# A gated recurrent attention on eight cores: sigmoid by exp and ln, split operands in the norms, and new orders

## The chip, the cores and the metric

The kernel runs on all 8 cores of one Trainium2 chip. Each core works by itself, on its own copy of the program and its own tokens; they exchange nothing. The metric is the device time of the slowest core, in microseconds (us). The engines of a core are PE (matrix products), DVE (vector), ACT (activations by table), POOL (general) and SP, which here only issues transfers. All data is float32; fp32r is the format of an operand that PE reads in one pass, where a plain fp32 product takes several.

## The reference

Two sequences of 1024 tokens with 128 features pass through eight layers of linear attention and a feed-forward part, and their result is gated by a mixture of 32 experts on the normalised input:

```python
xn = layernorm(x)                                   # eps 1e-5
s = xn
for i in range(8):
    r = s
    Q  = elu(einsum(s, Wq[i]) + bq[i]) + 1          # 16 heads x 64
    Kf = elu(einsum(s, Wk[i]) + bk[i]) + 1
    V  = einsum(s, Wv[i]) + bv[i]
    KV, sumK = sum(Kf * V, tokens), sum(Kf, tokens)
    att = Q * KV / (Q * sumK + 1e-6)
    s = layer_norm(gelu(att @ Wo[i] + bo[i]) + r)   # eps 1e-6, scale, bias
    r = s
    h = gelu(s @ W1[i] + b1[i])                     # 512 hidden
    s = layer_norm(gelu(h @ W2[i] + b2[i]) + r)
g = silu(moe(xn))     # softmax over 32, 4 of 8 groups, 4 experts, plus a shared one
out = x + s * g
```

Sums over tokens run over a whole sequence of 1024, so each core computes the state of its whole sequence and, in the last layer, only its own 256 tokens of query and output. The quotient Q / (Q * sumK + 1e-6) is written by both kernels with a function of ln: with c = sumK / 1e-6 it is (1 / sumK) * cphi / (1 + cphi), a sigmoid of ln(c * phi).

## The kernel before

The state lies features by tokens: 128 partitions, 1024 columns, in two halves a and b of 512. The 1024 projected features (16 heads x 64) are eight blocks of 128, numbered 0 to 7, and so a step has a name such as `k:3_b`: the key product of block 3, half b.

A projection of the state splits both operands in an upper fp32r part and the remainder, and PE sums three products in a PSUM bank (L647 to L649). Then, per block and half:

- key: ACT takes exp of it (`exp_k`, L769). In blocks 0, 1, 3, 5, 6 and 7 DVE clamps that at 1 (`clamp_k`, L935) and takes the larger of it and the projection plus 1, with a sum over tokens (`phi_k`, L943). In blocks 2 and 4 ACT also takes relu (L775) and DVE adds (L951).
- value: DVE multiplies with phi_k and sums (`kv`, L959).
- query: ACT takes exp (`exp_q`, L782), DVE cuts it at 1 as an integer of 2^24 steps (`curve_q`, L965; in the changed kernel `cut_q`), then the larger of it and the projection (`phi_q`, L971). ACT takes ln of that (L787) and, once sums over keys are known, tanh of half (ln phi + ln c) (L800). 
- from the sums of keys and values DVE makes a mean and scales the output weights with it (`scale_wo`, L1011), in two groups of four blocks; POOL sums the scaled weights (`wsum`, L857) for the constant half of the sigmoid, which goes in the bias of `gelu_y`.

Then come, for each half: eight output products (`out`, L668), gelu (L815), the sum with the state (`sum1`, L1055), a norm by two fp32 products with constant matrices (`centre`, L680, `average`, L686) with square, ln and exp(-0.5 ln) between them (L829, L834, L839), `norm1` and `mid` (L1071, L1077), four up products (L694) with gelu (`hidden`, L820), four down products (L701), gelu (L824), and a second norm, which ends in the two fp32r parts of the new state (`state_hi`, L1083, `state_lo`, L1087). 

The experts are computed meanwhile, in pairs, on the core's 256 tokens: `pair_up` (L712), tanh, sigmoid, silu, product, and a weight that PE spreads with a 32-row product (`pair_spread`, L726) and DVE multiplies in (L1041).

The weights of the next layer are split during a layer: DVE makes the upper parts (L1095, L1100) and the query's lower part (L1104), POOL the lower parts of key and value (L849).

The order of each engine's steps is written out by hand in tables (`PE_ORDER`, `ACT_ORDER`, `DVE_ORDER`, `POOL_ORDER`, and `..._LAST` for the last layer), a cycle that each layer repeats. A minus sign behind a step says that it belongs to the layer before. PE's fills go to PSUM banks by the table `BANK_STEPS`. Engines run their own list in order and wait by semaphores; ACT loads a table whenever the next function isn't in the loaded one (L756): exp and ln share one, tanh and gelu another.

## Time and profile before

| | us |
|---|---|
| median of 3 runs | 647.46 (647.22 to 680.93) |
| profiled execution, its own time | 647.09 |
| its span, slowest core | 645.4 |
| spans of the eight cores | 640.5 to 645.4 |
| PE busy, share of the span | 581.9 (90%) |
| ACT busy | 573.8 (89%) |
| DVE busy | 492.9 (76%) |
| POOL busy | 69.0 (11%) |

The difference between the profiled time and its span, 1.7 us, lies outside the first and last instruction. Busy times are unions of durations, and an instruction's duration includes its way through the engine: two that follow each other overlap by some 0.1 us on ACT and DVE and by 0.17 on PE. The start of one to the start of the next is what an instruction costs in a full engine. The numbers L... are lines of the kernel.

### The profile page before, as it was taken

Reading aid. Unit: us, or ns where it says so; the run is one execution under the profiler, and the core shown is the slowest. Engines: PE = TensorE matmul, PEld = TensorE weight load, DVE = VectorE, ACT = ScalarE, POOL = GpSimd, SP = SyncE. Lnnn points to the kernel's source line nnn. Section 1 sums busy time; section 2 is a strip of 40 time slices with the busy share of each in tenths; the row PEclk is TensorE's granted clock in tenths of the full one; section 3 lists DMA queues with packets and bytes.
Section 4 is the critical chain, followed back from the end, with each engine's and each line's share of the span. In section 5 each row is a group of like instructions: output and inputs, shape, how many; then the busy total and the mean of one; then the engine's idle time right before and its main releaser. Section 6 shows DMA issues by size and latency. Waiting matters only on the chain. (4 is left out here: it accounts for less than half of the span.)

```text
span 645.4 us, 7340 instructions; the slowest of 8 cores (640.5 to 645.4 us)
## 1 busy us (share of the span) xinstructions
PE 581.9 (90%) x1896; PEld 350.0 (54%) x1896; DVE 492.9 (76%) x1284; ACT 573.8 (89%) x853; POOL 69.0 (11%) x72
## 2 busy tenths in 40 slices
PE   0598899989999899998999989999899998999875
PEld 0476335765457644676446764467544675446654
DVE  6599875996669966699566995679956899557952
ACT  2489889999899998999889999899998999989665
POOL 5100120001200012000120001300013000130010
PEclk9999999999999999998999989999999999999999
DMA  6520102001120001200013000120001200010000
GB/s 182 160 104 0 33 21 94 17 1 33 50 68 16 1 33 49 83 1 1 33 49 82 3 0 34 50 82 2 1 33 58 73 2 1 31 72 33 1 1 9
DMA packets 14090, 25.66 MB, mean 40 GB/s; under 512 B 2112, under 2 KB 3552, under 8 KB 13792
## 3 DMA queue, kind: packets, MB, share of 16 engines
q1 hardware_dynamic: 12752, 23.21, 11.5%
q10 hardware_dynamic: 1296, 1.97, 1.0%
q8 instruction: 16, 0.26, 0.2%
q14 instruction: 26, 0.21, 0.1%
HBM read 25.04 MB, written 0.13 MB: 39 GB/s over the span
## 5 line engine op out<-in xcount | busy, mean ns | idle before, releaser
L756 ACT ACT_TABLE_LOAD x106 | 136.0, 1283 | 2.8 <-PEq L124 0.9
L668 PE MATMUL bank<-query,wo_scaled 128*128 128x512 f32 (+1 forms) x240 | 106.5, 582 | 5.2 <-DVE part_kv L959 3.2
L769 ACT ACTIVATE phi_k<-bank,table_f 128x512 f32<-128x512 f32 x128 | 85.3, 692 | 7.6 <-PE bank L649 4.9
L959 DVE CUSTOM_DVE_ANT_0 phi_k<-phi_k,bank 128x512 f32<-128x512 f32 x128 | 85.5, 683 | 0.0
L971 DVE SCALAR_TENSOR_TENSOR query<-bank,bias_q,query 128x512 f32<-128x512 f32 (+1 forms) x120 | 85.1, 727 | 0.1
L782 ACT ACTIVATE query<-bank,table_f 128x512 f32<-128x512 f32 (+1 forms) x120 | 79.2, 679 | 3.2 <-PE bank L649 2.2
L800 ACT ACTIVATE query<-query,half_ln_c 128x512 f32<-128x512 f32 (+1 forms) x120 | 74.9, 696 | 1.8 <-DVE half_ln_c L986 1.7
L787 ACT ACTIVATE query<-query 128x512 f32<-128x512 f32 (+1 forms) x120 | 71.8, 620 | 3.0 <-DVE query L971 2.9
L668 PEld LDWEIGHTS bank<-query,wo_scaled 128*128 128x128 f32 x240 | 44.5, 190 | 50.0 <-issue 36.7
L943 DVE SCALAR_TENSOR_TENSOR phi_k<-bank,bias_k,phi_k 128x512 f32<-128x512 f32 x96 | 71.0, 746 | 0.9
L647 PE MATMUL bank<-state_h,wq_h 128*128 128x512 f32 (+1 forms) x120 | 51.6, 430 | 17.7 <-DVE phi_k L943 17.1
L647 PE MATMUL bank<-state_h,wk_h 128*128 128x512 f32 x128 | 56.2, 439 | 9.0 <-PEq L124 6.3
L647 PE MATMUL bank<-state_h,wv_h 128*128 128x512 f32 x128 | 61.1, 477 | 1.5 <-DVE part_kv L959 0.7
L694 PE MATMUL bank<-mid,up 128*128 128x512 f32 (+1 forms) x120 | 56.0, 580 | 3.0 <-issue 2.2
L701 PE MATMUL bank<-hidden,ff 128*128 128x512 f32 (+1 forms) x120 | 56.8, 587 | 0.0
L857 POOL TENSOR_TENSOR wo_scaled_sum<-wo_scaled 128x512 f32<-128x512 f32 x8 | 10.9, 1359 | 412.5 <-DVE wo_scaled L1011 412.5
L648 PE MATMUL bank<-state_h,wv_l 128*128 128x512 f32 x128 | 52.8, 413 | 0.0
L649 PE MATMUL bank<-state_l,wv_h 128*128 128x512 f32 x128 | 52.7, 412 | 0.0
L648 PE MATMUL bank<-state_h,wk_l 128*128 128x512 f32 x128 | 50.8, 397 | 0.0
L649 PE MATMUL bank<-state_l,wk_h 128*128 128x512 f32 x128 | 50.8, 397 | 0.0
L965 DVE TENSOR_SCALAR query<-query 128x512 int32<-128x512 f32 (+1 forms) x120 | 48.3, 411 | 3.0 <-ACT query L782 3.0
L935 DVE TENSOR_SCALAR phi_k<-phi_k 128x512 f32<-128x512 f32 x96 | 39.8, 422 | 12.2 <-ACT phi_k L769 12.2
(165 smaller groups left out, 972.7 us busy)
## 6 DMA issues: line engine op xcount, KB each, us to landing
wo<-in_wo SPq DMA_DIRECT2D x16, 256.0 KB, 2.6
raw_k<-in_wqkv SPq DMA_DIRECT2D x14, 256.0 KB, 2.7
raw_v<-in_wqkv SPq DMA_DIRECT2D x14, 256.0 KB, 3.3
raw_q<-in_wqkv SPq DMA_DIRECT2D x14, 256.0 KB, 4.0
w<-in_w SPq DMA_DIRECT2D x1, 2176.0 KB, 18.7
ff<-in_ff SPq DMA_DIRECT2D x8, 256.0 KB, 2.6
up<-in_ff SPq DMA_DIRECT2D x7, 256.0 KB, 2.6
w<-in_w SPq DMA_DIRECT2D x1, 1088.0 KB, 4.9
```

Source lines behind the costliest of these rows:

```text
L647: pe.matmul(o, w_h[m][g][:, cols], state_h[:, at], start=True, stop=False)
L648: pe.matmul(o, w_l[m][g][:, cols], state_h[:, at], start=False, stop=False)
L649: pe.matmul(o, w_h[m][g][:, cols], state_l[:, at], start=False, stop=True).then_inc(ready, 1)
L668: pe.matmul(bank_of(kind, 0, h)[:, 0:n], wg[:, b, :], query[u % RING_Q][:, 0:n], start=(b == 0), stop=(b == CB - 1)).then_inc(out_done[h], 1)
L756: sc.preload_act_table_set(name)
L769: sc.activation(phi_k[u % RING_K][:, :], bank_of("k", b, h)[:, :], ACT.Exp, bias=table_f[:, layer, 1, b:b + 1]).then_inc(exp_k_done, 1)
L782: sc.activation(query[u % RING_Q][:, 0:n], bank_of("q", b, h)[:, 0:n], ACT.Exp, scale=1.0 / Q_STEPS, bias=table_f[:, layer, 0, b:b + 1]).t ...
L787: sc.activation(query[u % RING_Q][:, 0:n], query[u % RING_Q][:, 0:n], ACT.Ln, bias=Q_FLOOR)\
L800: sc.activation(query[u % RING_Q][:, 0:n], query[u % RING_Q][:, 0:n], ACT.Tanh, scale=0.5, bias=half_c[:, b:b + 1]).then_inc(tanh_done, 1)
L943: v.scalar_tensor_tensor(out=place[:, :], in0=bank_of("k", b, h)[:, :], scalar=bias_k1[:, layer, b:b + 1], in1=place[:, :], op0=ALU.add, o ...
L959: v.tensor_tensor_reduce(place[:, :], place[:, :], bank_of("v", b, h)[:, :], 1.0, 0.0, ALU.mult, ALU.add, part_kv[:, h, b:b + 1]).then_inc ...
L971: v.scalar_tensor_tensor(out=place, in0=bank_of("q", b, h)[:, 0:n], scalar=bias_q1[:, layer, b:b + 1], in1=place.bitcast(I32), op0=ALU.add ...
```

## The change

What it does, part by part:

1. The attention's sigmoid. ACT now computes ln(1 + c phi) with c as the scale of the activation (`ln_q`) and exp(-ln(1 + c phi)) (`inv_q`), both in the table of exp and ln. The output is 1 minus this, and the minus and the 1 go in the scaled weights and the bias. Tanh in the layer, `lnc` and `half` are gone.
2. Keys. The exponential is written as a saturating int32 in steps of 2^-31, so that 1 is the largest value; the clamp and the relu are gone and each block takes one `phi_k`. Key weights are scaled by 2^31 (POOL's `scale_k`), query weights by 2^24 on POOL too (`scale_q`), and their lower parts are made on POOL.
3. Norms. The sum and the square are split on DVE in an upper and a lower fp32r part (`upper`, `lower`, `sq_upper`, `sq_lower`), and each norm product is two matmuls of these instead of an fp32 one. 
4. Up product. `mid` is split (`mid_hi`, `mid_lo`) and so are the weights (`upper_up` on DVE, `split_up` on POOL): three matmuls instead of an fp32 one.
5. Opening. x comes features by tokens, its norm is computed as the others are, with no transposes; the expert weights load behind the first layer's. The output is stored features by tokens.
6. Experts. Their weights go to DRAM and come back spread over 64 rows each, three loads a layer, instead of `pair_spread`. The gate is ready before the last norm ends, and the end is a product and a sum.
7. New tables of orders and banks for all engines, three of each (first layer, cycle, last layer); PE's RING_Q is 18 instead of 20; the routing steps stand two at a time in the first two layers.

```diff
-                        sc.activation(query[u % RING_Q][:, 0:n], query[u % RING_Q][:, 0:n], ACT.Ln, bias=Q_FLOOR)\
-                            .then_inc(ln_phi_done, 1)
...
-                        sc.activation(query[u % RING_Q][:, 0:n], query[u % RING_Q][:, 0:n], ACT.Tanh, scale=0.5,
-                                      bias=half_c[:, b:b + 1]).then_inc(tanh_done, 1)
+                elif kind == "ln_q":
+                    sc.wait_ge(slope_done, 2 * layer + b // 4 + 1)
+                    sc.wait_ge(phi_q_done, u + 1)
+                    sc.activation(query[u % RING_Q][:, 0:n], query[u % RING_Q][:, 0:n], ACT.Ln, bias=1.0,
+                                  scale=slope[:, b:b + 1]).then_inc(ln_q_done, 1)
+                elif kind == "inv_q":
+                    sc.wait_ge(ln_q_done, u + 1)
+                    sc.activation(query[u % RING_Q][:, 0:n], query[u % RING_Q][:, 0:n], ACT.Exp, scale=-1.0)\
+                        .then_inc(inv_q_done, 1)
...
-                        v.tensor_scalar(phi_k[u % RING_K][:, :], phi_k[u % RING_K][:, :], 1.0, None, ALU.min)\
-                            .then_inc(clamp_done, 1)
...
+                    sc.activation(phi_k[u % RING_K][:, :].bitcast(I32), bank_of("k", b, h)[:, :], ACT.Exp,
+                                  scale=1.0 / K_STEPS, bias=bias_ke[:, layer, b:b + 1]).then_inc(exp_k_done, 1)
...
-                        pe.matmul(bank_of(kind, None, h)[:, 0:width(layer)], centre[:, :], y[:, at], start=True, stop=True)\
-                            .then_inc(centred[k][h], 1)
+                        pe.matmul(o, centre[:, :], part_h[:, at], start=True, stop=False)
+                        pe.matmul(o, centre[:, :], part_l[:, at], start=False, stop=True).then_inc(centred[h], 1)
...
-                        pe.matmul(bank_of(kind, b, h)[:, 0:width(layer)], up[:, cols], mid[:, at], start=True, stop=True)\
-                            .then_inc(up_ready[h], 1)
+                    pe.matmul(o, up_h[:, cols], part_h[:, at], start=True, stop=False)
+                    pe.matmul(o, up_l[:, cols], part_h[:, at], start=False, stop=False)
+                    pe.matmul(o, up_h[:, cols], part_l[:, at], start=False, stop=True).then_inc(up_ready[h], 1)
...
+                elif kind in ("upper1", "upper2"):
+                    k = int(kind[-1]) - 1
+                    v.wait_ge(sum_done[k][h], layer + 1)
+                    v.tensor_copy(part_h[:, at], y[:, at]).then_inc(y_upper[h], 1)
+                elif kind in ("lower1", "lower2"):
+                    k = int(kind[-1]) - 1
+                    v.wait_ge(y_upper[h], split_turn(SPLIT_SUMS, layer, k, h))
+                    v.tensor_tensor(part_l[:, at], y[:, at], part_h[:, at].bitcast(F32), ALU.subtract)\
+                        .then_inc(y_lower[h], 1)
...
+                    pool.tensor_scalar(raw[m][b][:, :], raw[m][b][:, :], steps_, 1.0, ALU.mult, ALU.mult)\
+                        .then_inc(raw_scaled[m][b], 1)
...
-                split_v:0- split_k:0- split_k:1- split_v:1- wsum
+            split_up- split_q:0- split_k:0- split_v:0- split_k:1- split_q:1- scale_q:1 scale_k:0 wsum scale_q:0
+            scale_k:1 split_v:1
```

DVE before, behind the second scaling of wo in a middle layer, from the first norm of half a (L1071, L1077) through the weights of the next layer (raw_q, raw_k, raw_v are loaded, w._h and w._l their parts, silu and expert_hidden the experts'):

```order
L1071 SCALAR_TENSOR_TENSOR mid<-bank3,table_g,y 128x512
L1077 TENSOR_SCALAR mid<-mid,table_g 128x512
L1026 TENSOR_SCALAR silu0<-silu0 128x256
L1095 CAST wk_h0<-raw_k0 128x512
L1055 SCALAR_TENSOR_TENSOR y<-state,table_g,y 128x512
L1095 CAST wv_h0<-raw_v0 128x512
L1030 SCALAR_TENSOR_TENSOR silu0<-bank6,b13,silu0 128x256
L1104 SCALAR_TENSOR_TENSOR wq_l1<-raw_q1,wq_h1 128x512
L1026 TENSOR_SCALAR silu1<-silu1 128x256
L1095 CAST wk_h1<-raw_k1 128x512
```

The sum of half b (L1055) stands behind half a's norm there. DVE in the change, the same place: half a's square is split (L1084, L1088), then two casts of weights, then half b's sum and its split (L1064, L1075, L1079), then half a's norm (L1098), half b's square, and mid's parts (L1104, L1108):

```order
L1084 CAST part_h<-y 128x512
L1088 TENSOR_TENSOR part_l<-y,part_h 128x512
L1129 CAST wk_h0<-raw_k0 128x512
L1129 CAST wq_h0<-raw_q0 128x512
L1064 SCALAR_TENSOR_TENSOR y<-state,table_g,y 128x512
L1075 CAST part_h<-y 128x512
L1079 TENSOR_TENSOR part_l<-y,part_h 128x512
L1034 TENSOR_TENSOR expert_hidden<-expert_hidden,spread2 128x256
L1098 SCALAR_TENSOR_TENSOR mid<-bank7,table_g,y 128x512
```

Half b's sum and split now stand ahead of half a's norm. POOL before, one layer, from the sum of the scaled weights:

```order
L857 TENSOR_TENSOR wo_scaled_sum<-wo_scaled 128x512
L857 TENSOR_TENSOR wo_scaled_sum<-wo_scaled_sum 128x256
L857 TENSOR_TENSOR wo_scaled_sum<-wo_scaled_sum 128x128
L849 TENSOR_TENSOR wv_l0<-raw_v0,wv_h0 128x512
L849 TENSOR_TENSOR wk_l0<-raw_k0,wk_h0 128x512
L849 TENSOR_TENSOR wk_l1<-raw_k1,wk_h1 128x512
L849 TENSOR_TENSOR wv_l1<-raw_v1,wv_h1 128x512
```

And in the change, the same place, with the scalings (L769) and the splits of the up and the query weights, in the order in which DVE's casts release them:

```order
L790 TENSOR_TENSOR wo_scaled_sum<-wo_scaled_sum 128x128
L769 TENSOR_SCALAR raw_q0<-raw_q0 128x512
L769 TENSOR_SCALAR raw_k1<-raw_k1 128x512
L774 TENSOR_TENSOR wv_l1<-raw_v1,wv_h1 128x512
L782 TENSOR_TENSOR up_l<-up,up_h 128x512
L774 TENSOR_TENSOR wq_l0<-raw_q0,wq_h0 128x512
L774 TENSOR_TENSOR wk_l0<-raw_k0,wk_h0 128x512
L774 TENSOR_TENSOR wv_l0<-raw_v0,wv_h0 128x512
L774 TENSOR_TENSOR wk_l1<-raw_k1,wk_h1 128x512
L774 TENSOR_TENSOR wq_l1<-raw_q1,wq_h1 128x512
```

Between two sums of scaled weights POOL has eleven instructions instead of four (two scalings stand ahead of the sum). ACT before, from the last key's exponential of a layer to the first of the next norm: L756 is a table load, L800 tanh, L787 ln, L782 exp:

```order
L769 ACTIVATE phi_k<-bank,table_f 128x512
L756 ACT_TABLE_LOAD
L800 ACTIVATE query<-query,half_ln_c 128x512 x4
L756 ACT_TABLE_LOAD
L782 ACTIVATE query<-bank,table_f 128x512
L787 ACTIVATE query<-query 128x512
L794 ACTIVATE ln_c<-guard 128x4
L756 ACT_TABLE_LOAD
L800 ACTIVATE query<-query,half_ln_c 128x512 x7
L756 ACT_TABLE_LOAD
L787 ACTIVATE query<-query 128x512 x3
L756 ACT_TABLE_LOAD
```

And in the change, from the last logarithms and exponentials (L675, L679) to half b's gelu (L720):

```order
L679 ACTIVATE query<-query 128x512
L653 ACT_TABLE_LOAD
L720 ACTIVATE y<-bank,bias_y 128x512
L653 ACT_TABLE_LOAD
L675 ACTIVATE query<-query,slope 128x512
L679 ACTIVATE query<-query 128x512 x2
L734 ACTIVATE y<-bank 128x512
L653 ACT_TABLE_LOAD
L720 ACTIVATE y<-bank,bias_y 128x512
L653 ACT_TABLE_LOAD
```

The loads stand now around the gelus alone: the lists of all layers hold 64 of them, where those of before hold 106 (and 2 of the opening).

## Rows read from the trace of the kernel before

**Rows 1.** Windows: busy us (and count) of PE, PEld, DVE, ACT, POOL; granted clock; DMA; GB/s.

```profile
406.00:485.00 79.00, 75.89 (x246) 44.34 (x244) 62.47 (x161) 75.57 (x112) 8.04 (x7) 1.00 0.12 34
...
416.00:427.00 11.00, 11.00 (x33) 5.62 (x32) 5.35 (x12) 10.12 (x13) 1.26 (x1) 1.00 0.42 123
...
300.00:305.00 5.00, 3.09 (x7) 0.62 0.01 2
305.00:310.00 5.00, 5.00 (x14) 0.69 0.16 52
```

**Rows 2.** PE's timeline: start us, us, instruction; opening, a middle layer, last layer.

```profile
26.78 0.77 PE L647 MATMUL bank<-state_h,wk_h 128*128 128x512 f32 x1 [6.25 <-PEq L124]
...
403.93 2.74 PE L668 MATMUL bank<-query,wo_scaled 128*128 128x512 f32 x6
406.51 2.74 PE L694 MATMUL bank<-mid,up 128*128 128x512 f32 x6
...
424.42 0.72 PE L647 MATMUL bank<-state_h,wk_h 128*128 128x512 f32 x1
...
440.98 0.40 PE L648 MATMUL bank<-state_h,wk_l 128*128 128x512 f32 x1
441.21 0.39 PE L649 MATMUL bank<-state_l,wk_h 128*128 128x512 f32 x1
...
582.26 0.50 PE L647 MATMUL bank<-state_h,wk_h 128*128 128x512 f32 x1 [0.38 <-DVE state_l L1087]
```

**Rows 3.** The page: part 2, GB/s in slices of 16 us, and part 5, a group.

```profile
GB/s 182 160 104 0 33 21 94 17 1 33 50 68 16 1 33 49 83 1 1 33 49 82 3 0 34 50 82 2 1 33 58 73 2 1 31 72 33 1 1 9
...
L756 ACT ACT_TABLE_LOAD x106 | 136.0, 1283 | 2.8 <-PEq L124 0.9
```

**Rows 4.** ACT's timeline, a table load and the activation behind it.

```profile
411.71 1.28 ACT L756 ACT_TABLE_LOAD   x1
413.00 0.69 ACT L834 ACTIVATE y<-bank,ln_eps 128x512 f32<-128x512 f32 x1
```

**Rows 5.** DVE's timeline: opening, a middle layer, the end; in brackets idle time before.

```profile
23.19 0.43 DVE L207 TENSOR_SCALAR wq_h<-raw_q 128x512 fp32r<-128x512 f32 x1 [2.69 <-DMA raw_q<-in_wqkv]
...
408.89 1.65 DVE L1104 SCALAR_TENSOR_TENSOR wq_l<-raw_q,wq_h 128x512 fp32r<-128x512 f32 x1
410.46 1.35 DVE L1026 TENSOR_SCALAR silu<-silu 128x256 f32<-128x256 f32 x1
...
427.17 0.43 DVE L935 TENSOR_SCALAR phi_k<-phi_k 128x512 f32<-128x512 f32 x1 [1.25 <-ACT phi_k L769]
...
428.38 0.76 DVE L965 TENSOR_SCALAR query<-query 128x512 int32<-128x512 f32 x2
...
447.43 0.75 DVE L943 SCALAR_TENSOR_TENSOR phi_k<-bank,bias_k,phi_k 128x512 f32<-128x512 f32 x1
...
448.10 0.68 DVE L959 CUSTOM_DVE_ANT_0 phi_k<-phi_k,bank 128x512 f32<-128x512 f32 x1
...
448.71 0.42 DVE L965 TENSOR_SCALAR query<-query 128x512 int32<-128x512 f32 x1
...
452.66 1.40 DVE L971 SCALAR_TENSOR_TENSOR query<-bank,bias_q,query 128x512 f32<-128x512 f32 x2
...
470.75 0.69 DVE L1011 TENSOR_TENSOR wo_scaled<-wo,half_mean_v 128x512 f32<-128x512 f32 x1
...
642.64 0.42 DVE L1115 TENSOR_TENSOR result<-x_own,bank 128x256 f32<-128x256 f32 x1 [0.53 <-PE bank L747]
```

**Rows 6.** POOL's timeline of the same layer.

```profile
408.72 1.27 POOL L849 TENSOR_TENSOR wv_l<-raw_v,wv_h 128x512 fp32r<-128x512 f32 x1 [13.88 <-DVE wv_h L1095]
409.96 1.71 POOL L849 TENSOR_TENSOR wk_l<-raw_k,wk_h 128x512 fp32r<-128x512 f32 x1
```

**Rows 7.** Line 1104, all layers: duration ns min/median/max.

```profile
L1104 DVE SCALAR_TENSOR_TENSOR wq_l<-raw_q,wq_h x14: 684/1170/1770, 81.8 to 566.7; 128x512 fp32r<-128x512 f32 x14
```

**Rows 8.** POOL's groups (busy us, mean ns): its one-input instruction over 2048 columns.

```profile
L276 POOL TENSOR_SCALAR_AFFINE_SELECT select<-select 32x2048 f32<-32x2048 f32 x1 | 2.2, 2151 | 0.0
```

**Rows 9.** DMA issues of the opening: KB, median us to landing.

```profile
w<-in_w SPq DMA_DIRECT2D x1, 2176.0 KB, 18.7
```

More of the change, by code:

```diff
@@ L62, in recurrent_attention_gated_by_experts @@
     PER_GROUP = EXPERTS // GROUPS
-    TB, OB = S // P, OWN // P
+    OB = OWN // P
     N = S // 2
@@ L98, in recurrent_attention_gated_by_experts @@
         sb2, half_sb2 = sb("sb2", [P, 1]), sb("half_sb2", [P, 1])
-        select = sb("select", [EXPERTS, PAIRS, 2, P // 2])
-        x_own_t = sb("x_own_t", [P, OWN])
-        per = [P, OB, EXPERTS]
-        lg, prob = sb("logits", per), sb("prob", per)
+        per, by = [P, OB, EXPERTS], [P, OB, GROUPS, GROUPS]
+        most, lg, prob, masked, more, cw = sb("most", [P, OB]), *(sb(n, per) for n in (
+            "logits", "prob", "masked", "more", "cw"))
         earlier = sb("earlier", [P, GROUPS, GROUPS])
@@ new lines, in recurrent_attention_gated_by_experts @@
+        banks = [c.enter_context(nc.psum_tensor(f"bank{k}", [P, N], F32)) for k in range(8)]
+        x_in, tables_in, gate_in, w13_in, w2_in, b_in, x_own_in = halves("x_loaded"), *(sem(n) for n in (
+            "tables_loaded", "gate_weights_loaded", "w13_loaded", "w2_loaded", "expert_biases_loaded", "x_own_loaded"))
+        consts, centre_ready, tables_ready, halved = (sem(n) for n in (
+            "constants_ready", "centre_ready", "tables_ready", "halved_biases"))
+        first_centred, first_squared, first_var, first_ln, first_rstd, first_state, first_upper, first_lower = (
+            halves(f"first_{n}") for n in ("centred", "squared", "variance", "ln", "rstd", "state", "upper", "lower"))
@@ new lines, in parse @@
+        def parse(step):
+            late = len(step) - len(step.rstrip("-"))
+            name = step.rstrip("-")
+            half = None
+            if name[-2:] in ("_a", "_b"):
+                name, half = name[:-2], "ab".index(name[-1])
+            kind, _, block_ = name.partition(":")
+            return kind, int(block_) if block_ else None, half, late
+        BANK = {parse(step)[:3]: k for k, fills in enumerate(BANK_STEPS) for step in fills.split()}
+        UP_STEPS = ("pair_up", "pair_tanh", "pair_sigmoid", "pair_silu", "pair_product")
@@ new lines, in bank_of, with norm_turn, split_turn @@
+        def bank_of(kind, b, h):
+            return banks[bank_number(kind, b, h)]
+        def norm_turn(layer, k):
+            return 2 * layer + k + 1
+        def split_turn(split, layer, k, h):
+            of_layer = [j for j in range(2) if (j, h) in split]
+            return len(of_layer) * layer + of_layer.index(k) + 1
+        before = {}
+        last_in = {}
+        for fill in steps(PE_ORDERS):
+            kind, layer, h, b = fill
+            if kind in ("down", "out", "experts_out") and b > 0:
+                continue
+            bank = bank_number(kind, b, h)
+            before[fill] = last_in.get(bank)
+            last_in[bank] = fill
```

1791 lines of the change are left out of this document (920 added, 871 removed), and 16 rows, old and new, of the table BANK_STEPS.

## The prediction

> **What bounds the kernel now.** I read the windows by layer first, then each engine's timeline of one layer. Seven of the eight layers are alike: the first key product of one starts at 424.42 us, that of the last layer, two later, at 582.26, so a layer is 78.9 us [rows 2]. In 79 us ACT is busy 75.6, PE 75.9, DVE 62.5 [rows 1]: two engines look full. The timelines split the layer in two. In the attention stage, from the first key product to the second scaling of wo, DVE is the bound: it begins at 427.17 after a wait and ends its scaling at 471.44 [rows 5], and the 44.3 us between are what its instructions add up to at their paces (below), so it never waits. In the closing stage, 471.4 to 503.3 (31.9 us), PE runs without a gap (11.00 of 11 us busy) [rows 1]. ACT is full because each layer has 14 table loads, 106 in all at 1.28 us [rows 3], and each is followed by its activation 0.01 us later [rows 4].
>
> **Paces.** Durations overlap, so I price by start to start. PE: an fp32 matmul of 512 columns is two instructions, six take 2.58 us, so 0.86 us for one product; a split-operand one 0.23 us [rows 2]. DVE: phi_k 0.67, kv 0.61, phi_q 1.40 - 0.74 = 0.66, cut or clamp 0.76 - 0.42 = 0.34 [rows 5]. A dependent pair pays whole durations: a cast 0.42, a two-operand subtraction 0.69.
>
> **PE per layer.** Now 144 split matmuls x 0.23 = 33.5, 40 fp32 products x 0.86 = 34.4, pairs and spreads 3.9: 71.8 us. The change makes the eight norm products two split matmuls each and the eight up products three (40 more: 9.3 us), takes 16 fp32 products away (13.8) and the spreads (1.3): 66.0.
>
> **ACT per layer.** 75.6 - 14 x 1.28 = 57.7. Four relus (0.6 each) and two small logarithms go (2.8); Ln with a scale and Exp take the places of Ln and Tanh, one operand's worth dearer and cheaper, so nothing. The order has 64 loads, 8 per layer: 54.9 + 10.3 = 65.2, that is 10.4 less. The price of a load is from its row, taken as it stands. The Trainium skill (ScalarE: Activation LUTs, What ACT_TABLE_LOAD costs) adds a drain of 1.38 us to each switch; the rows show none of it (0.01 us to the activation). By the page the change would save 18.8 us of ACT per layer instead of 10.4.
>
> **DVE per layer.** 62.5 less twelve clamps (4.1) and two query splits (1.8, now POOL's) plus eight casts (0.34) and eight subtractions (0.61) for the norms, 7.6, plus 1.7 for mid and the up weights: 65.9. No engine then has less than 65 us, so 66 is a floor that only perfect overlap reaches; the two stages decide.
>
> **Attention stage: 47.0 becomes 42.0.** DVE has there 16 phi_k (10.8), 16 kv (9.8), 13 cuts (4.4), 13 phi_q (8.6), small sums and two scalings (3.1), the b half's norm (4.6 with its splits): 41.3, of which the first 1.9 fill the wait for the first exponential. That wait was 2.75 (424.42 to 427.17); it is now 2.0. So 2.0 + 39.4 = 41.4, and 0.6 for POOL (below). ACT has 38 us in it, PE 38: both are covered by DVE.
>
> **Closing stage: 31.9 becomes 37.4.** PE's work falls to 26.5, but what is late next is the chain of half a, which gains four casts and four subtractions and the lower part of mid, and shares DVE with half b, whose sums stand ahead of norm1_a. From the second scaling (time 0): the cuts, phi_q, two Ln, Exp and a load, 5.1; gelu_y and sum/cast/subtract 2.75, centre 0.65 (two split matmuls, 0.17 to land): 8.6; ACT's load, Ln and two Exp end at 8.8, square 9.4; then gelu_y_b between two loads, 12.6; Ln and rstd 14.0; norm1_a, b's square parts, mid's two parts, 17.0; b's variance, Ln, rstd and a load: hidden:0_a at 19.2. From there four hidden and two tanh 3.3, down 1.05, gelu 0.7, sum parts 1.85, centre 0.85, square 0.6, its parts 1.15, variance 0.85, Ln and rstd 1.35, norm and the state's parts 2.0: 13.7. Together 32.9 with POOL out of the way.
> POOL is not out of the way. It has now seven splits and two scalings in this stage instead of four splits, and DVE's casts and subtractions stand between them. What a meeting costs is in the trace: POOL's split runs 408.72 to 409.99, DVE's subtraction issued at 408.89 takes 1.65 instead of 0.69, POOL's next split then 1.71 instead of 1.26, and DVE's next 256-column step 1.35 instead of 0.29 [rows 5, 6]. Over the fourteen such subtractions the least is 0.68, the median 1.17 and the most 1.77 [rows 7]: 0.5 us per meeting at the middle. Eight of the meetings lie on the chain (two beside the wo sums, v:1, up, q:0, k:0, and one or two of the last three through mid_lo_b): 4.0 us. The two scalings on POOL have no row; from 0.54 (512 columns of the select at 1.05 ns) [rows 8] to 1.27 (a split); I take 0.65, the one-input row, and its other end adds 1.2 us per layer if all of it showed.
> PE idles 4 us or so ahead of b's centre product. Where it idled 2 to 3 us before, the granted clock was 0.62 and 0.69 in the two stretches of 5 us from 300 (PE busy 3.09 of the first), that is partly at 1.2 GHz, and 1.00 over another whole layer [rows 1]. I add 0.5 us per layer (bounds 0 and 2, the up products at double).
> 32.9 + 4.0 + 0.5 = 37.4; a layer is 79.4.
>
> **Opening: 26.8 becomes 17.3.** The first key product waited for DVE's split of the query weights, which came at 23.19 after a wait of 2.69 [rows 5] behind 2.2 MB of expert weights, landing after 18.7 us [rows 9]. These now load later. Ahead of the last query half lie 2.1 MB, at the 182 GB/s of the first slice [rows 3] 11.8 us; then its split 1.1, tables 0.7, two key splits 1.4, norm, upper part, copy, lower part 2.3: 17.3. Bounds: 14, if both query halves arrive while the norm still runs, and 22, if they arrive as late as 17. The first layer keeps its 3.0 us over the others (582.26 - 26.78 = 7 x 78.9 + 3.2).
>
> **Last layer: 63.1 becomes 59.5.** Its attention loses 2.6 us (clamps 4.1, parts 1.5). Its tail gains 2.4 us of casts and subtractions at 256 columns and loses 3.4: gate tanh with its load, sigmoid, transposes, which stood before the last addition at 642.64 [rows 5]. Bounds 57 and 62.
>
> **Sum.** 17.3 + 3.0 + 7 x 79.4 + 59.5 = 635.6, plus 1.7 outside the span: 637 us. The same sum for now gives 26.8 + 3.0 + 7 x 78.9 + 63.1 + 1.7 = 646.9, the profiled 647.09; the median of the runs is 647.46, so no correction.
> The rest costs nothing measurable: the expert weights' rows through DRAM are issued a stage ahead of their use; saturating integers replace a clamp one for one; the nine routing steps lie in layers 0 and 1 (1.6 us each, in the first layer's 3.0 and DVE's idle time).
>
> **Rivals.** (1) POOL's work falls beside DVE's waits. Before, the 1.65 us subtraction delayed nobody. Closing is then 33 to 35.5, a layer 75 to 77.5, the time 606 to 624. For it: DVE waits in the chain for ACT four times. Against: DVE's busy 66 us leaves only 13 per layer. (2) Slower: DVE and POOL exclude each other for a whole instruction, and in this order the meetings come back to back, because each cast releases the very split that blocks the next instruction (upper_q:0, then split_q:0 against upper1_b, split_k:0 against lower1_b). Then each costs the full 1.27 us, 8 us instead of 4, and the longer idle time brings PE down to 1.2 GHz: closing 41 to 42.5, a layer 83 to 84.5, the time 662 to 673. It is slower than before from a closing stage of 38.8 us, and by over 2% from 40.7. For it: POOL's 1.71 is DVE's instruction waited out, in full. Against: the fourteen subtractions spread from 0.68 to 1.77, so a meeting costs anything from none to all. The Trainium skill (SBUF — State Buffer, Terms) says that VectorE and GpSimd hold their shared port pair exclusively for the whole instruction; this case's rows agree in each meeting, and the page would make rival 2 the forecast where arrivals coincide. (3) The loads do not go: the order shows 64, so only the length can differ; at 1.28 it cannot.
>
> **Numbers.** Forecast, closing 35.5 to 39: 624 to 648, 0.42. Rival 1: 0.24. Between the forecast and rival 2, 648 to 660: 0.13. Rival 2: 0.11. Below 606 (stages overlap better than their order) 0.06, beyond 673 0.04. No change that can be told apart is within 2%, 634.5 to 660.4. Faster: 0.24 + 0.06 + 0.15 of the forecast's part; slower 0.15; same 0.40. The range 606 to 663 leaves about 0.2 out.
>
> **What would show it.** ACT_TABLE_LOAD x64 at 1.28. A layer of 79.4, attention 42.0 with DVE without a wait, closing 37.4 with PE idle some 10 us. DVE casts and subtractions at mean 0.2 to 0.5 us over their least. First key product at 17.3. Wrong if the closing stage is under 35.5 or over 39, or if attention is bound by ACT or by loads.

## The result and the profile after

The changed kernel takes 658.23 us (median of 9 runs, 656.9 to 683.92), the kernel before 648.23 (10 runs). The ratio is 1.015, with a 95% interval of 1.0137 to 1.0164: slower by 1.5%, less than 2% but beyond what the measurement is uncertain by. In some executions, of either kernel, some cores run at a lower clock from start to end; the medians hold these executions and the ratios leave them out. The profiled execution took 657.58 us, its slowest core (core 4) 655.9. The forecast was 637, faster by 1.6%; the time lies in its range of 606 to 663, on the other side of the kernel before.

The page of the changed kernel, parts 1, 2 and 5, answers to [rows 1] and [rows 3], and the granted clock of the kernel before stands under it:

```profile
PE 556.0 (85%) x1922; PEld 367.1 (56%) x1922; DVE 557.2 (85%) x1291; ACT 490.8 (75%) x761; POOL 113.0 (17%) x116
...
PEclk9999989997799989999899998999989999899986
...
L653 ACT ACT_TABLE_LOAD x63 | 80.8, 1283 | 1.1
```

```profile
PEclk9999999999999999998999989999999999999999
```

ACT lost 83 us of work and PE 26. DVE rose by 64, though its instructions by the prediction's sum add only 3.4 us a layer. So much of its busy time is no work: its instructions exceed the shortest of their kind by 52.9 us in all, each beside a POOL instruction, where the kernel before has 17.2. And PE's clock is short of full in more slices.

I read the stages from the first key product and the end of the second wo scaling. Layers 3 to 5 (counted from 0) are alike. The windows are of layer 4: attention, closing, and two pieces of the closing (columns as in [rows 1]):

```profile
348.64:389.58 40.94, 40.42 (x160) 29.71 (x160) 40.54 (x113) 35.30 (x59) 0.00 (x0) 1.00 0.03 7
389.58:430.90 41.32, 30.55 (x87) 16.97 (x86) 31.75 (x51) 28.81 (x42) 15.51 (x14) 0.92 0.21 67
403.70:407.40 3.70, 0.00 (x1) 0.04 (x1) 3.63 (x4) 1.23 (x2) 3.00 (x2) 0.66 0.06 23
407.00:412.00 5.00, 4.60 (x12) 3.72 (x13) 3.51 (x7) 0.60 (x1) 0.00 (x0) 0.53 0.24 86
```

| | forecast | measured |
|---|---|---|
| first key product | 17.3 | 20.68 (17.8 to 20.9 by core) |
| attention stage | 42.0 | 40.94 |
| closing stage | 37.4 | 41.1 to 41.6 (mean 41.3) |
| a middle layer | 79.4 | 82.0 to 82.5 |
| all seven layers before the last | 7 x 79.4 + 3.0 = 558.8 | 573.0 |
| last layer | 59.5 | 62.3 |
| outside the span | 1.7 | 1.7 |

The attention stage did better than forecast. The closing stage did not. DVE's timeline in it, where POOL works beside it:

```profile
389.50 1.83 DVE L895 TENSOR_SCALAR query<-query 128x512 int32<-128x512 f32 x2
...
392.57 0.74 DVE L895 TENSOR_SCALAR query<-query 128x512 int32<-128x512 f32 x1
...
398.54 1.50 DVE L1134 CAST up_h<-up 128x512 fp32r<-128x512 f32 x1
...
400.30 1.48 DVE L1129 CAST wq_h<-raw_q 128x512 fp32r<-128x512 f32 x1
...
404.21 1.37 DVE L1075 CAST part_h<-y 128x512 fp32r<-128x512 f32 x1
405.62 1.63 DVE L1079 TENSOR_TENSOR part_l<-y,part_h 128x512 fp32r<-128x512 f32 x1
...
416.65 1.40 DVE L1018 TENSOR_SCALAR silu<-silu 128x256 f32<-128x256 f32 x1 [1.33 <-ACT silu L711]
418.09 0.48 DVE L1022 SCALAR_TENSOR_TENSOR silu<-bank,b,silu 128x256 f32<-128x256 f32 x1
418.49 0.84 DVE L1018 TENSOR_SCALAR silu<-silu 128x256 f32<-128x256 f32 x1
...
425.63 0.98 DVE L1088 TENSOR_TENSOR part_l<-y,part_h 128x512 fp32r<-128x512 f32 x1
```

And POOL's:

```profile
389.66 1.38 POOL L790 TENSOR_TENSOR wo_scaled_sum<-wo_scaled 128x512 f32<-128x512 f32 x1 [46.33 <-DVE wo_scaled L933]
...
392.42 0.61 POOL L769 TENSOR_SCALAR raw_q<-raw_q 128x512 f32<-128x512 f32 x1
...
398.37 1.38 POOL L774 TENSOR_TENSOR wv_l<-raw_v,wv_h 128x512 fp32r<-128x512 f32 x1 [4.59 <-DVE wv_h L1129]
400.12 1.38 POOL L782 TENSOR_TENSOR up_l<-up,up_h 128x512 fp32r<-128x512 f32 x1 [0.36 <-DVE up_h L1134]
403.59 1.70 POOL L774 TENSOR_TENSOR wq_l<-raw_q,wq_h 128x512 fp32r<-128x512 f32 x1 [2.10 <-DVE wq_h L1129]
405.26 1.44 POOL L774 TENSOR_TENSOR wk_l<-raw_k,wk_h 128x512 fp32r<-128x512 f32 x1
...
416.63 1.27 POOL L774 TENSOR_TENSOR wk_l<-raw_k,wk_h 128x512 fp32r<-128x512 f32 x1
417.86 1.32 POOL L774 TENSOR_TENSOR wq_l<-raw_q,wq_h 128x512 fp32r<-128x512 f32 x1
...
425.19 0.89 POOL L769 TENSOR_SCALAR raw_q<-raw_q 128x512 f32<-128x512 f32 x1 [6.00 <-DMA raw_q<-in_wqkv]
```

A cut or a cast takes 0.42 us elsewhere, a subtraction 0.69, the sigmoid's half 0.29. Each of the long ones runs beside a POOL instruction and ends 0.15 to 0.6 us after it: it waited it out. What it loses is, within 0.15 us, what was left of POOL's instruction when it started: 0.94 to 1.12 us for six of them, less where POOL's instruction was shorter or well under way. Nine instructions have such a meeting in this layer, 7.4 us together (1.08, 0.33, 1.08, 1.08, 0.95, 0.94, 1.12, 0.57, 0.29). The SCALAR_TENSOR_TENSOR at 418.09 reads PSUM, runs while POOL splits (417.86 to 419.18) and takes its usual 0.48. This is the term that the sum had too small. PE's timeline shows a second one:

```profile
407.40 0.77 PE L557 MATMUL bank<-part_h,centre 128*128 128x512 f32 x1 [3.71 <-DVE part_l L1079]
407.96 0.63 PE L558 MATMUL bank<-part_l,centre 128*128 128x512 f32 x1
408.39 3.54 PE L600 MATMUL bank<-x_own_t,w 128*128 128x256 f32 x8
411.44 0.71 PE L569 MATMUL bank<-part_h,average 128*128 128x512 f32 x1
```

PE idled 3.71 us, and the next products run at 1.2 GHz (granted clock 0.53 in the window from 407): the eight expert instructions ahead of half b's average take 3.54 us; [rows 1] showed such a fall before.

### The profile page after: what moved, and what is told of

Same layout as the page of the kernel before. It is cut to its first block, busy times and chain, and to the rows that moved or that the text cites. A ratio compares the mean times of both kernels' runs of the same rounds, so it can differ in the third digit from the quotient of the medians.

```text
span 655.9 us, 7273 instructions; the slowest of 8 cores (649.8 to 655.9 us)
## 1 busy us (share of the span) xinstructions
PE 556.0 (85%) x1922; PEld 367.1 (56%) x1922; DVE 557.2 (85%) x1291; ACT 490.8 (75%) x761; POOL 113.0 (17%) x116
## 4 chain that ended last, share of the span: by engine, by line
DVE 44%; PE 30%; issue 15%; ACT 8%; DMA 2%; DVEq 0%; ACTq 0%
DVE phi_k L890 6%; DVE query L899 6%; DVE phi_k L881 6%; DVE query L895 5%; PE bank L590 5%; PE bank L503 4%; PE bank L505 4%; PE bank L504 4%; PE bank L600 2%; DVE part_h L1075 2%; PE bank L582 2%; DMA raw_q<-in_wqkv 2%; ACT query L675 2%; DVE y L1064 2%; DVE part_l L1079 2%
## 5 line engine op out<-in xcount | busy, mean ns | idle before, releaser
L661 ACT ACTIVATE phi_k<-bank,bias_k_exp 128x512 int32<-128x512 f32 x128 | 86.3, 688 | 33.2 <-PE bank L505 32.7
L544 PE MATMUL bank<-query,wo_scaled 128*128 128x512 f32 (+1 forms) x240 | 109.0, 590 | 0.6 <-ACT query L679 0.2
L881 DVE SCALAR_TENSOR_TENSOR phi_k<-bank,bias_k,phi_k 128x512 f32<-128x512 f32 x128 | 91.6, 745 | 2.2 <-ACT phi_k L661 1.2
L675 ACT ACTIVATE query<-query,slope 128x512 f32<-128x512 f32 (+1 forms) x120 | 83.4, 714 | 7.0 <-DVE slope L909 3.8
L653 ACT ACT_TABLE_LOAD x63 | 80.8, 1283 | 1.1
L679 ACT ACTIVATE query<-query 128x512 f32<-128x512 f32 (+1 forms) x120 | 70.3, 619 | 0.1
L544 PEld LDWEIGHTS bank<-query,wo_scaled 128*128 128x128 f32 x240 | 44.0, 192 | 43.6 <-issue 29.9
L590 PE MATMUL bank<-hidden,ff 128*128 128x512 f32 (+1 forms) x120 | 56.7, 608 | 3.0 <-ACT hidden L725 3.0
L895 DVE TENSOR_SCALAR query<-query 128x512 int32<-128x512 f32 (+1 forms) x120 | 57.7, 495 | 0.5 <-ACT query L670 0.5
L503 PE MATMUL bank<-state_h,wk_h 128*128 128x512 f32 x128 | 53.4, 417 | 5.3 <-DVE state_l L1119 5.3
L503 PE MATMUL bank<-state_h,wv_h 128*128 128x512 f32 x128 | 52.7, 411 | 5.3 <-DVE part_kv L890 3.3
L725 ACT ACTIVATE hidden<-bank,table_g 128x512 f32<-128x512 f32 (+1 forms) x60 | 39.4, 676 | 16.0 <-PE bank L584 15.7
L504 PE MATMUL bank<-state_h,wv_l 128*128 128x512 f32 x128 | 50.8, 397 | 0.0
L504 PE MATMUL bank<-state_h,wq_l 128*128 128x512 f32 (+1 forms) x120 | 47.0, 392 | 0.0
```

The costliest lines, as they stand in the source:

```text
L503: pe.matmul(o, w_h[m][g][:, cols], state_h[:, at], start=True, stop=False)
L504: pe.matmul(o, w_l[m][g][:, cols], state_h[:, at], start=False, stop=False)
L544: pe.matmul(bank_of(kind, 0, h)[:, 0:n], wg[:, b, :], query[u % RING_Q][:, 0:n], start=(b == 0), stop=(b == CB - 1)).then_inc(out_done[h], 1)
L590: ins = pe.matmul(bank_of(kind, 0, h)[:, 0:width(layer)], ff2[:, b, :], hidden[:, b, tokens(layer, h)], start=(b == 0), stop=(b == FB - 1))
L653: sc.preload_act_table_set(table)
L661: sc.activation(phi_k[u % RING_K][:, :].bitcast(I32), bank_of("k", b, h)[:, :], ACT.Exp, scale=1.0 / K_STEPS, bias=bias_ke[:, layer, b:b + ...
```

## The experiments

Times are medians; before was 646.4 to 647.4 in these comparisons (648.2 in the changed kernel's). Stages are of layers 3 to 5.

| run | us | ratio to before, 95% | attention | closing |
|---|---|---|---|---|
| changed kernel | 658.2 | 1.015 (1.0137 to 1.0164) | 40.9 | 41.1 to 41.6 |
| e1 small splits | 610.2 | 0.944 (0.938 to 0.950) | 41.0 | 34.3 |
| e2 warm | 649.4 | 1.003 (0.999 to 1.007) | 41.0 | 39.4 to 39.9 |
| e3 pairs moved | 657.1 | 1.013 (1.008 to 1.018) | 41.0 | 41.0 |
| e4 fp32 norms | 628.3 | 0.968 (0.962 to 0.974) | 41.6 | 35.9 |
| e5 DVE lower | 616.6 | 0.953 (0.951 to 0.955) | 41.3 | 34.3 |
| e6 opening, tail | 653.9 | 1.010 (1.008 to 1.013) | 40.9 | 40.8 to 41.4 |
| e7 e5 + e6 + cuts | 614.4 | 0.948 (0.945 to 0.951) | 42.0 | 33.4 |
| e8 e7 + half b fp32 | 608.4 | 0.939 (0.937 to 0.942) | 42.0 | 32.7 |
| e9 e8, opening again | 613.4 | 0.942 (0.940 to 0.944) | 42.0 | 32.7 |
| e10 e5 + POOL in attention | 640.5 | 0.986 (0.980 to 0.991) | 43.6 to 44.5 | 34.3 |

**e1, small splits.**

```diff
-                    pool.tensor_tensor(w_l[m][b][:, :], raw[m][b][:, :], w_h[m][b][:, :].bitcast(F32),
+                    some = slice(0, 16)
+                    pool.tensor_tensor(w_l[m][b][:, some], raw[m][b][:, some], w_h[m][b][:, some].bitcast(F32),
```

(and the same 16 columns for `split_up`, except in the first layer)

> The changed kernel with the next layer's lower weight parts (split_k, split_q, split_v, and split_up after the first layer) subtracted by POOL over 16 columns instead of 512. Left out: the other 496 columns of these parts, which keep their old values. All waits and orders stay. The changed kernel takes 658.2 us, its closing stage 41.3 us in a middle layer. Theory A (DVE and POOL exclude each other, and seven of the delayed DVE instructions lie on the chain, 6 us a layer): closing 34 to 36, time 612 to 625. Theory B (the chain itself is longer than I added up, or the clock makes it so, and the meetings are mostly beside it, as in my forecast of 4 us or less): closing 38 or more, time 636 to 650. If POOL cost nothing at all: 656 to 660.

610.2 us. Windows of its layer 4, attention and closing:

```profile
320.65:361.61 40.96, 40.43 (x160) 29.70 (x160) 40.55 (x113) 35.31 (x59) 0.00 (x0) 1.00 0.03 7
361.61:395.88 34.27, 28.67 (x88) 15.32 (x87) 26.53 (x52) 28.83 (x42) 7.43 (x14) 1.00 0.25 81
```

DVE executes the same 51 or 52 instructions in the closing stage and is busy 26.5 us instead of 31.8. The stage falls by 7.0 us, the granted clock is 1.00 again. Theory A holds; the stage is in its range and the time a little below it. The splits' meetings are worth 7.0 us a layer here, together with the lower clock that follows from them. What is left, 34.3, still has 1.4 us of meetings with the sums and scalings (two cuts), and is to be laid beside the 32.9 of the bare chain.

**e2, warm.**

```diff
+                    if kind == "centre1" and h == 1 and layer:
+                        for _ in range(WARM):
+                            pe.matmul(o, centre[:, :], state_h[:, at], start=True, stop=True)
```

> The changed kernel with 13 more split products (0.23 us each, 3.0 us together) that PE makes from the old state into the bank of half b's first centre product, just ahead of that product, where PE idles 3.7 us in a middle layer. Their result is overwritten; nothing waits for them but PE itself. Clock theory (that idle time brings PE to the lower clock, and the centre product, the expert products and the average behind it then take twice their time on the chain): closing 41.3 becomes 39 to 40, time 642 to 650. Rival (the slow products are covered by ACT and DVE): 656 to 660. Should the fillers themselves run at the lower clock they take 5.6 us and delay the chain: 660 to 670.

649.4 us. PE in the same place of layer 4:

```profile
398.23 3.11 PE L558 MATMUL bank<-state_h,centre 128*128 128x512 f32 x13
402.06 0.50 PE L561 MATMUL bank<-part_h,centre 128*128 128x512 f32 x1 [0.72 <-DVE part_l L1083]
...
402.62 1.89 PE L604 MATMUL bank<-x_own_t,w 128*128 128x256 f32 x8
```

The fillers ran at full speed, the expert instructions took 1.89 us instead of 3.54, the closing stage 1.5 to 2.1 us less in layers 3 to 5. The clock is on the chain; it costs that much, not the 0.5 I had taken, and about its bound of 2. The POOL meetings were still there (36.9 us of excess in the closing stages of layers 2 to 6, 37.2 in the changed kernel's).

**e3, pairs moved.**

```diff
-            pair_up:0 var1_a centre1_b pair_up:1 pair_up:2 var1_b up:0_a up:1_a up:2_a up:3_a down:0_a down:1_a
+            pair_up:0 var1_a pair_up:1 centre1_b var1_b up:0_a up:1_a up:2_a up:3_a pair_up:2 down:0_a down:1_a
```

(with it the banks of the second and third pair change places, and `weight_columns` stands behind `pair_product:2`)

> The changed kernel with PE's expert products in another place: the second pair ahead of half b's centre product (in the idle 3.7 us) instead of behind it, the third behind half a's up products, so that nothing stands between centre and average of half b. In the trace the average is ready to start at about 410.4 and starts at 411.44, behind eight expert instructions that take 3.54 us at the lower clock. If the queue costs what these rows say, 1.0 us a layer, and the shorter idle time gives back some of the clock: closing 39 to 40.3, time 643 to 652. If the chain has this slack elsewhere (DVE, norm1 of half a): 656 to 660.

657.1 us; 0.1 to 0.6 us a layer, no more. PE there:

```profile
409.31 0.77 PE L569 MATMUL bank<-part_h,average 128*128 128x512 f32 x1 [1.97 <-DVE part_l L1088]
...
410.45 0.77 PE L582 MATMUL bank<-part_h,up_h 128*128 128x512 f32 x1
...
415.65 1.02 PE L600 MATMUL bank<-x_own_t,w 128*128 128x256 f32 x4
416.51 3.60 PE L590 MATMUL bank<-hidden,ff 128*128 128x512 f32 x8
```

The average no longer waits in the queue, but behind the second idle gap (1.97 us, 2 us after one of 2.85) PE runs at 1.2 GHz, and now the up products pay: 5.2 us for twelve from 410.45, 2.8 in the changed kernel. Behind the expert products they had run at full speed, as the clock was back by then. The third pair, too, now stands ahead of the down products (415.65 to 416.51). The expected 1.0 us went there. My expectation had this only as a gain.

**e4, fp32 norms.**

```diff
-        SPLIT_SUMS, SPLIT_SQUARES = [(0, 0), (0, 1), (1, 0), (1, 1)], [(0, 0), (0, 1), (1, 0), (1, 1)]
+        SPLIT_SUMS, SPLIT_SQUARES = [], []
```

(and `upper1`, `lower1`, `sq_upper1`, ... out of DVE's orders)

> The changed kernel with part 3 of the change undone: no upper and lower parts of sums and squares, and every norm product is one fp32 matmul of the plain sum or square, as before. DVE has 16 instructions (7.6 us) less per layer, PE 3.1 us more. Theory (the casts and subtractions are dear because they stand one behind the other on the chain and meet POOL): each of half a's four norm products comes 0.75 us sooner, the two meetings of half b's parts (1.9 us) go, attention loses 2.3 us of DVE: a layer 75 to 77 us, time 608 to 630. Rival (the fp32 products on PE cost as much as they save on DVE): 650 to 660.

628.3 us: undoing part 3 alone makes the changed kernel 30 us faster, and 3.2% faster than before. The time is in the theory's range and a layer, 77.5, just above it. The closing stage falls to 35.9, and not because the meetings went: DVE's excess in it is 7.2 us, 7.4 in the changed kernel. The two on half b's parts are gone, but the sum in front of them, both of whose tensors lie in SBUF, and an expert product now meet the same splits (384.78 to 386.04 and 386.00 to 387.72 on POOL), by 0.84 and 1.08 us:

```profile
385.00 1.59 DVE L1064 SCALAR_TENSOR_TENSOR y<-state,table_g,y 128x512 f32<-128x512 f32 x1 [0.30 <-ACT y L720]
386.51 1.49 DVE L1034 TENSOR_TENSOR expert_hidden<-expert_hidden,spread 128x256 f32<-128x256 f32 x1
```

The granted clock of the stage is 1.00. So the meetings cost the stage its 7 us together with the parts on its chain; without these parts it bears nearly all the meetings and is only 1.6 us longer than in e1. Attention rises by 0.7 instead of falling by 2.3: DVE has less to do there (38.97 us busy of 41.61), PE has more (41.03).

**e5, DVE lower.**

```diff
+                elif kind in ("lower_k", "lower_q", "lower_v"):
+                    v.wait_ge(w_upper[m][b], layer + 2)
+                    v.tensor_tensor(w_l[m][b][:, :], raw[m][b][:, :], w_h[m][b][:, :].bitcast(F32),
+                                    ALU.subtract).then_inc(w_split[m][b], 1)
...
-            split_up- split_q:0- split_k:0- split_v:0- split_k:1- split_q:1- scale_q:1 scale_k:0 wsum scale_q:0
-            scale_k:1 split_v:1
+            split_q:0- split_k:0- split_v:0- split_k:1- split_q:1- split_up scale_q:1 scale_k:0 wsum scale_q:0
+            scale_k:1
```

(In layers 1 and up POOL skips the five splits that are left with a minus.)

> The changed kernel, complete, with the lower weight parts of layers 2 to 7 subtracted by DVE instead of POOL, each where DVE waits in the trace: key 1 ahead of half a's sum, value 1 and query 1 ahead of half b's norm, key 0 and query 0 ahead of the experts' sigmoid, value 0 ahead of half a's second sum. The up weights are cast in the attention stage, and POOL subtracts their lower part there, beside DVE instructions that read PSUM. DVE has 3.7 us more of work per layer. Theory A (meetings with POOL on the chain are what the closing stage paid): closing 34.3 to 35.5 as in the run with 16 columns, attention 41.0 to 41.6, time 610 to 622. Theory B (DVE itself is the scarce engine of the closing stage, and the run with 16 columns gained because work went): closing 37 to 39, time 630 to 645.

616.6 us, 6.3% under the changed kernel, with everything computed. Windows of layer 4:

```profile
325.65:367.11 41.46, 40.85 (x160) 29.55 (x160) 40.87 (x114) 35.81 (x60) 2.47 (x3) 1.00 0.02 7
367.11:401.38 34.27, 28.66 (x87) 15.31 (x87) 29.32 (x56) 28.61 (x42) 3.96 (x5) 1.00 0.28 81
```

DVE does six subtractions more than in e1, the up weights' cast moved ahead of the stage, and the closing stage takes the same 34.27: they fit in its waits. Against the changed kernel DVE executes five instructions more in this stage and is busy 2.4 us less. Theory B is out.

**e6, opening and tail.** The opening of the changed kernel, DVE:

```profile
14.38 1.29 DVE L943 TENSOR_SCALAR bias_k_exp<-table_f 128x64 f32<-128x64 f32 x1
15.59 1.30 DVE L945 TENSOR_SCALAR bias_k<-table_f 128x64 f32<-128x64 f32 x1
16.81 0.18 DVE L947 TENSOR_SCALAR bias_q<-table_f 128x64 f32<-128x64 f32 x1
```

POOL splits value weights from 14.35 to 16.83: two meetings, 2.2 us, where I had 0.7 for all four tables.

```diff
-            centre split_first:2 split_first:3 tables split_first:1 split_first:0 first_norm_a first_hi_a copy_own
-            first_lo_a logits first_norm_b first_hi_b phi_k:0_a phi_k:1_a kv:0_a cut_q:0_a
+            centre split_first:0 split_first:1 tables first_norm_a first_hi_a first_lo_a split_first:2 copy_own
+            split_first:3 phi_k:0_a first_norm_b first_hi_b phi_k:1_a logits kv:0_a cut_q:0_a
...
-            first_centre_a first_average_a first_centre_b first_average_b gate_logits k:0_a k:1_a q:0_a
+            first_centre_a first_average_a first_centre_b first_average_b k:0_a k:1_a gate_logits q:0_a
...
+            def keep_busy(kind, layer, o):
+                for _ in range(TAIL[kind] if layer == LAST else 0):
+                    pe.matmul(o, centre[:, :], state_h[:, 0:OWN], start=True, stop=True)
```

> The changed kernel with two places altered, which are read apart in the trace. Opening: DVE splits the first key weights and makes its tables ahead of half a's state, and the query weights behind it; PE multiplies the gate's logits behind two key products. In the changed kernel half a's rstd is done at 10.9 us, but the first key product starts at 20.7, behind the query splits (11.4 to 14.5) and two table instructions that take 1.29 us each beside POOL's split, 0.18 otherwise. Expected: first key product at 13.5 to 15.5. If the weights' arrival or the logits bind instead: 17 to 19. Tail of the last layer: PE makes 12, 8, 12, 12 and 8 more products of 256 columns ahead of its two centre products, two averages and the first up product, into the same banks, overwritten. Clock theory (PE runs at the lower clock from the wo products to the end, a split product at 0.21 instead of 0.11 us): closing of the last layer 23.9 becomes 20 to 21.5. Both: 647 to 651; neither 656 to 660.

653.9 us, between the range for both (647 to 651) and that for neither. The key product starts at 14.82, as expected, but the first layer's attention stage takes 46.1 us instead of 39.7: nothing is gained. The tail is. Closing of the last layer, the changed kernel:

```profile
629.77:653.71 23.94, 12.44 (x43) 8.96 (x41) 8.34 (x20) 13.25 (x23) 2.46 (x3) 0.71 0.00 1
```

This run:

```profile
628.46:648.81 20.35, 14.38 (x90) 11.93 (x90) 8.56 (x21) 12.36 (x22) 2.45 (x3) 1.00 0.00 1
```

On the eight cores, 22.1 to 24.0 becomes 20.3 to 20.4. Before, the experts' output products stood in PE's waits of this stage (granted clock 0.99, 21.2 us); the change had moved them to the attention stage.

**e7 and e8.**

```diff
-            ... phi_q:3_b cut_q:4_b mean:1 phi_q:4_b scale_wo:1 cut_q:5_b cut_q:6_b ...
+            ... phi_q:3_b cut_q:4_b mean:1 phi_q:4_b cut_q:5_b cut_q:6_b scale_wo:1 ...
```

> The two runs before in one kernel, and one step of DVE more: the cuts of blocks 5 and 6 of half b stand ahead of the second scaling of wo, so that POOL's sum of the scaled weights (1.38 us) meets phi_q, which reads PSUM, and not a cut (1.83 us for two in the trace instead of 0.75). By the meetings: 0.5 to 1 us a layer less than the run with DVE's subtractions; opening and tail 5 to 9 us less: 597 to 610. If the meetings with the sum are beside the chain: 603 to 614.

614.4 us, above its first range and just over the end of its second. Opening as in e6; the cuts moved 0.7 us from the closing stage to attention and saved 0.2 a layer, though no meeting is left in the closing stage (1.4 us of excess before): the meeting with the sum of the scaled weights was almost beside the chain. e8 takes the (0, 1) entries out of the two split lists:

> As the run before, with half b's first norm on fp32 products of the plain sum and square again (half a's two norms and half b's second stay split). DVE has four instructions (1.9 us) less in the closing stage and PE 0.8 us more. If half b's parts stand on the chain (norm1_a is queued behind them, and half b's rstd must end before the first gelu of the up products): 0.7 to 1.5 us a layer less, 590 to 602. If they fill waits: as the run before, or up to 0.4 us a layer slower.

608.4 us, 6.1% under the kernel before, the best of all. It saves 0.65 to 0.7 us a layer in layers 3 to 5, just short of its first case (0.7 to 1.5); the time is above that case's 590 to 602, as the run that it builds on came out above its own. Half b's parts stood on the chain.

**e9, the opening again.**

```diff
-            ... first_average_b k:0_a k:1_a gate_logits q:0_a v:0_a k:2_a k:3_a
+            ... first_average_b k:0_a k:1_a q:0_a v:0_a k:2_a gate_logits k:3_a
```

(and DVE's steps for the logits, the query's second split and the first two `phi_k` to match)

> The kernel of the run with half b's first norm on fp32 products, with the opening mended: PE multiplies the gate's logits behind the first query, value and third key product instead of behind the second key product. In the run before, the first key product started at 15.3 instead of 20.7, but the first layer's attention stage grew from 39.7 to 46.0 us: PE stood 5 us at the logits, whose bank was free only when DVE, behind the second half's norm, had taken the second key block. If that wait is what ate the gain: attention of the first layer 41 to 42.5, time 603 to 606 (608.4 before). If the arrival of the weights or the split of the query weights is what binds: 607 to 610.

613.4 us, and the ratio is 0.942 beside e8's 0.939: no gain, and my cause for e6's loss falls. On core 1 the first key product starts at 13.3, and the first attention stage takes 47.0 us, where 41 to 42.5 was expected, and ends at 60.3. By core that stage ends at 58.1 to 61.4; in the changed kernel it ends at 56.7 to 60.4. PE on core 1:

```profile
19.49 0.77 PE L504 MATMUL bank<-state_h,wv_h 128*128 128x512 f32 x1 [3.81 <-DVE state L967]
```

The wait at the logits became a wait of 3.81 us at the first value product, whose bank half b's norm still holds. Its windows from there on:

```profile
20.00:25.00 5.00, 3.78 (x12) 3.02 (x11) 3.55 (x10) 0.90 (x2) 0.00 (x0) 0.50 1.00 321
25.00:30.00 5.00, 5.00 (x15) 3.92 (x14) 1.80 (x5) 1.42 (x3) 0.00 (x0) 0.59 0.93 261
```

PE waits, falls to 1.2 GHz and stays there until 29 us. In the changed kernel PE started at 20.7 and had its full pace, 0.23 us for a split product, from 26. As this trace reads, starting half a earlier helps only as far as half b's bank comes free; no run tested it.

**e10, POOL in attention.**

```diff
+                    for _ in range(8 if 0 < layer < LAST else 0):
+                        turns += 1
+                        pool.wait_ge(idle_done, turns)
+                        pool.tensor_tensor(idle_out[:, :], idle_in[:, :], idle_in[:, :], ALU.subtract)\
+                            .then_inc(idle_done, 1)
```

> The complete kernel with DVE's subtractions (616.6 us), plus eight more subtractions of 128x512 by POOL per layer (layers 1 to 6) from an idle tile into another, right behind the split of the up weights: 10 us of POOL beside DVE's phi_k, kv and phi_q, which read PSUM, and some three cuts and two small sums, which read SBUF alone. It adds work and leaves nothing out. Rule A (only DVE instructions that read and write SBUF alone wait for POOL, as the rows of the changed kernel show): each cut costs at most 1.1 more: attention 41.3 becomes 43 to 46, time 626 to 645. Rule B (DVE and POOL exclude each other whatever they read): attention 50 to 52, time 668 to 680. If the meetings cost nothing: 616 to 618.

640.5 us; attention 41.3 becomes 43.6 to 44.5. POOL and DVE in layer 4:

```profile
351.06 8.99 POOL L791 TENSOR_TENSOR idle_out<-idle_in 128x512 f32<-128x512 f32 x8
```

```profile
351.64 0.68 DVE L900 CUSTOM_DVE_ANT_0 phi_k<-phi_k,bank 128x512 f32<-128x512 f32 x1
...
352.24 0.74 DVE L891 SCALAR_TENSOR_TENSOR phi_k<-bank,bias_k,phi_k 128x512 f32<-128x512 f32 x1
...
353.58 1.03 DVE L905 TENSOR_SCALAR query<-query 128x512 int32<-128x512 f32 x1
354.54 0.99 DVE L915 TENSOR_TENSOR sum_k<-part_k 128x4 f32<-128x4 f32 x1
...
355.64 1.27 DVE L905 TENSOR_SCALAR query<-query 128x512 int32<-128x512 f32 x1
```

Of the DVE instructions that read PSUM, 54 began while one of these POOL instructions ran, and none took over 0.02 us more than its least; two cuts and a sum of four columns paid 2.3 us in each layer. That is rule A. In layers 2 to 6 the stage grew by 2.3 to 3.1 us, so up to 0.8 of it is not told by the meetings. The profiled execution took 632.0 us, 15.7 over e5's, and the stages account for that; the timed ones took 639.7 to 642.5, and what is longer in them is open.

## Why the prediction was wrong

- **Table loads**: right, 64 at 1283 ns (63 in the layers and one ahead of them). **Attention**: 1.1 us too high; DVE is busy 40.54 of 40.94 us, as forecast. But PE, put at 38 us and covered, is busy 40.42, and in e4 the stage did not shrink when DVE had less to do: DVE is not its only bound.
- **POOL's meetings**, "0.5 us per meeting at the middle", eight on the chain, 4.0 us: this is the step that failed. The spread of 0.68 to 1.77 in [rows 7] is no distribution to take a median of. Laid beside POOL's timeline, seven of the fourteen subtractions have no POOL instruction beside them and take 0.68 or 0.69, the seven others have one and take 1.65 to 1.77; the median of 1.17 is the middle between two groups and no instruction's time. A subtraction that met POOL had paid 0.96 to 1.09 already there. In the changed kernel six of nine meetings cost 0.94 to 1.12, the other three 0.29 to 0.57. DVE loses 7.4 us to them in a closing stage, and by e1 and e2 the stage is 5 to 5.5 us longer for them. Two scalings were missing from the count as well: four stand in the stage, not two.
- **Rival 2** had nearly this price and this closing stage (41 to 42.5), at 0.11. Its time of 662 to 673 was not reached, as the attention stage was shorter than in its sum. The objection to it, that a meeting "costs anything from none to all", took instructions that met nobody for cheap meetings. The Trainium skill (SBUF — State Buffer, SBUF: two separate sides) says which DVE instructions hold the pair: those in a two-port mode, or those with two SBUF inputs against a GpSimd instruction that reads SBUF. The cut, cast, subtraction and sigmoid rows agree, and so do e4's sum of two SBUF tensors, which waited 0.84 us, and the PSUM readers, which pass at 0.02 us.
- **The clock**, 0.5 us: mis-sized. The idle time ahead of half b's centre product was foreseen (4 us; it is 3.71), but its price is 1.5 to 2.1 us (e2, which fills this gap alone): eight expert instructions stood behind it on the way to the average and took 3.54 us instead of 1.89. It hangs on the meetings: with the splits shrunk (e1) the granted clock of the stage is 1.00.
- **The bare chain of the closing stage**, 32.9: somewhat short. With no meeting left in the stage it is 33.4 (e7), and 0.7 us of cuts that e7 makes ahead of it belong to it: 34.1. So the stage's 3.9 us over the forecast are about 1.2 of chain, 1 to 1.5 of meetings and 1 to 1.5 of clock.
- **Opening**, 17.3: 20.7 on the slowest core. The last query half's split began at 13.31, 1.5 us later than forecast; missing were 2.2 us of the two meetings and 0.85 for the logits' products ahead of the first key product; the rest took 1.2 us less than its sum. What I had not asked is whether an earlier start would pass: e6 and e9 start 6 to 7 us sooner than 20.7 and end the stage at about the same time.
- **The first layers**, 3.0 over the others: together the seven take 1.2 us less than seven of 82.03, the shortest of layers 3 to 5. Layer 0 is short (76.2; it has no expert steps), layer 1 long (85.7; routing stands in its closing stage).
- **Last layer**, 59.5: 62.3. With e6's tail, at full clock, it would be 58.7, so the sum was near; the clock, 0.71 in the tail, was missing.

Sum of the misses: +3.4 opening, 7 x 2.63 = +18.4 layers, -4.2 first layers, +2.8 last: +20.4, from 637.3 to 657.7. Moving POOL's subtractions to DVE turns the change into a gain of 4.7% with all its parts kept (e5). Undoing the split norms alone, with POOL's work left where it is, gives 3.2% (e4): it is the two together that cost.
